# A layer norm's statistics chain moved from the start of the second dispatch into the end of the first attention

## The diff under test

The buffers of the statistics (`st`) move from the dispatch into the core, where they outlive a block. In slot 8 of the last sequence of the first attention (`leads_at`), VectorE runs the first eight operations of the chain for sequences 0 to 6, then the slot's two turn copies and its output addition, and then the remaining five operations; ScalarE takes the root at the end of the slot. The second dispatch (`led` is true) normalizes the first sequence at once, then runs the eighth sequence's chain, with the first sequence's low part between its eighth and ninth operation, and then normalizes the second sequence. The first dispatch (`led` is false) keeps its order.

```diff
--- before.py
+++ after.py
@@ -69,6 +69,8 @@
         self.gate = self.sb("gate", [P, E_MOE])
         self.biases = self.sb("biases", [P, E_MOE, HB + 1])
         self.sums = self.sb("sums", [P, B])
+
+        self.st = stats_buffers(self, None, "st")
 
         self.logit, self.prob, self.best = (self.sb(name, [HALF, 2, E_MOE]) for name in ("logit", "prob", "best"))
         self.neg, self.total, self.inv, self.pair_sum = (self.sb(name, [HALF, 2, 1])
@@ -264,9 +266,15 @@
             s_sum, s_lg, s_neg, s_exp, s_ix = sem("summed"), sem("logits"), sem("neg_max"), sem("exp"), sem("index")
         after = (B, B + 1, B + 2, B + 3)
 
+        ready = slice(0, TT * (B - 1))
+
         def ends_at(b, k, slot):
 
             return route and isinstance(b, int) and b == B - 1 and k == slot
+
+        def leads_at(b, k, slot):
+
+            return alibi and b == B - 1 and k == slot
 
         def rest_at(b, k):
 
@@ -590,6 +598,8 @@
                         v_copy(b, k)
                     if ends_at(b, k, PAIRS):
                         norm_root(core, act, st, slice(0, TT * HALF), s_var, s_root, 2)
+                    if leads_at(b, k, PAIRS):
+                        norm_root(core, act, core.st, ready, s_var, s_root, 2)
                     if ends_at(b, k, PAIRS + 1):
                         after_high(after[0])
                         after_high(after[1])
@@ -700,7 +710,17 @@
                     rest_low(0)
                 dve.wait_ge(s_rel, 16)
 
+                def turns_and_output(b, k):
+                    turn_copy(b, k - 1, 2)
+                    turn_copy(b, k - 1, 4)
+                    add_output(b, k - 3)
+
                 def slot(b, k, work):
+                    if leads_at(b, k, PAIRS):
+                        dve.wait_ge(s_stat, TT * (B - 1))
+                        norm_chain(core, dve, link, core.st, ready, s_var, s_root, 2, rms=True,
+                                   meanwhile=lambda: turns_and_output(b, k))
+                        return
                     if "S" in work:
                         for o in range(8):
                             shift(b, k, o)
@@ -772,7 +792,7 @@
         combine_t = sb("combine_t", [P, B, TT, T])
         half_inv = sb("half_inv", [P, NT])
         slots_hi, slots_lo = slots_of_pair(core.pair_hi), slots_of_pair(core.pair_lo)
-        dispatch(core, pre, w, spare, combine_t, slots_hi, slots_lo, half_inv)
+        dispatch(core, pre, w, spare, combine_t, slots_hi, slots_lo, half_inv, att is None)
         core.end_phase()
         expert_out = sb("expert_out", [P, B, E_SLOT, S_SLOT])
         slot_experts(core, pre, w, spare, slots_hi, slots_lo, expert_out, core.b1_t, core.b2_t)
@@ -791,7 +811,7 @@
                  w["w2"][e].rearrange("(k p) d -> p k d", p=P)).then_inc(done, 16)
 
 
-def dispatch(core, pre, w, spare, combine_t, slots_hi, slots_lo, half_inv):
+def dispatch(core, pre, w, spare, combine_t, slots_hi, slots_lo, half_inv, led):
 
 
 
@@ -810,7 +830,8 @@
         def sem(name):
             return core.sem(f"{pre}d_{name}")
 
-        st = stats_buffers(core, ctx, pre + "_st")
+        st = core.st
+        rest_tiles = slice(TT * (B - 1) if led else 0, NT)
         gammas, emb_hi, emb_lo = core.gammas, core.emb_hi, core.emb_lo
         z = sb("z", [P, 2, TT, D])
         z_kept = sb("z_kept", [P, 2, TT, D])
@@ -872,8 +893,6 @@
             @block.vector
             def _(dve):
                 start_at_one(dve, s_slc)
-                norm_chain(core, dve, Links(dve, s_chain), st, ALL, s_var, s_root, 1, rms=True)
-
                 def normed(b, s):
                     if not isinstance(b, int) or b > 1:
 
@@ -946,15 +965,21 @@
                     if "L" in work:
                         invert(b, s)
 
-                normed(0, 0)
-                zt_low(0, 0)
-                normed(1, 1)
+                link = Links(dve, s_chain)
+                if led:
+                    normed(0, 0)
+                    norm_chain(core, dve, link, st, rest_tiles, s_var, s_root, 1, rms=True,
+                               meanwhile=lambda: zt_low(0, 0))
+                    normed(1, 1)
+                else:
+                    norm_chain(core, dve, link, st, rest_tiles, s_var, s_root, 1, rms=True)
+                    normed(0, 0)
+                    zt_low(0, 0)
+                    normed(1, 1)
                 steps(step, dve.Fori)
 
             @block.scalar
             def _(act):
-                norm_root(core, act, st, ALL, s_var, s_root, 1)
-
                 def zt_high(b, s):
                     act.wait_ge(s_zm, b + 1)
                     if not isinstance(b, int) or b > 1:
@@ -987,7 +1012,12 @@
                         if "Z" in work and k == 0:
                             zt_high(b + 1, 1 - s)
 
-                zt_high(0, 0)
+                if led:
+                    zt_high(0, 0)
+                    norm_root(core, act, st, rest_tiles, s_var, s_root, 1)
+                else:
+                    norm_root(core, act, st, rest_tiles, s_var, s_root, 1)
+                    zt_high(0, 0)
                 steps(step, act.Fori)
 
             @block.tensor
```

## What the kernel has to compute

```python
x = x + 0.5 * _L0_ffn_ref(_layernorm(x), ...)   # first dispatch
x = x + _L0_attn_ref(_layernorm(x), ...)        # first attention
x = x + 0.5 * _L0_ffn_ref(_layernorm(x), ...)   # second dispatch

def _layernorm(x, axis=-1, eps=1e-05):
    m = jnp.mean(x, axis=axis, keepdims=True)
    v = jnp.var(x, axis=axis, keepdims=True)
    return (x - m) / jnp.sqrt(v + eps)

def _L0_ffn_ref(...):
    xn = rmsnorm(x, norm_gamma)
    sn = rmsnorm(slot_embeds, slot_norm_gamma)
    logits = jnp.einsum('bnd,esd->bnes', xn, sn)
    dispatch = softmax(logits, axis=1)
    combine = softmax(logits.reshape(b, n, e * s), axis=-1)
    slots = jnp.einsum('bnd,bnes->besd', xn, dispatch)
    ...
```

## The kernel as it stood

| | before |
|---|---|
| time, median of 3 runs | 2020.67 us (2020.53 to 2025.0) |
| time of the profiled execution | 2022.84 us |
| span of the profiled execution | 2020.7 us |
| PE busy | 1881.8 us (93%) |
| DVE busy | 1749.1 us (87%) |
| ACT busy | 1453.5 us (72%) |
| POOL busy | 149.7 us (7%) |
| mean granted TensorE clock | 0.978 |

### Profiler output for the unedited kernel

The page is one execution under the profiler, slowest core; times in us unless marked ns, Lnnn a source line. Parts: engine busy times, 40 slices in busy tenths (PEclk is TensorE's granted clock), DMA queues, the critical chain, the costliest instruction groups (busy, mean ns, idle before and its releaser), DMA issues. The chain is left out here.

```text
span 2020.7 us, 40902 instructions
## 1 busy us (share of the span) xinstructions
PE 1881.8 (93%) x13345; PEld 1477.1 (73%) x13345; DVE 1749.1 (87%) x5201; ACT 1453.5 (72%) x3817; POOL 149.7 (7%) x132
## 2 busy tenths in 40 slices
PE   4989889999999999979989796999999999999698
PEld 3877767777777777757878585677777777777477
DVE  6877699999999999967776797999999999999797
ACT  3547378888878888846564785788878888878597
POOL 0003210000000000000030332000000000000032
PEclk9999999999999999989999898999999999999899
DMA  2002100000000000000011230000000000000122
GB/s 70 1 1 62 52 19 4 12 6 7 12 7 6 12 4 9 1 22 1 0 56 40 84 84 27 9 4 12 9 4 12 7 6 12 7 6 1 43 84 84
DMA packets 68938, 45.50 MB, mean 23 GB/s; under 512 B 9280, under 2 KB 61584, under 8 KB 68752
## 3 DMA queue, kind: packets, MB, share of 16 engines
q1 hardware_dynamic: 68752, 43.15, 7.4%
HBM read 32.56 MB, written 2.10 MB: 17 GB/s over the span
## 5 line engine op out<-in xcount | busy, mean ns | idle before, releaser
L523 ACT ACTIVATE a_prob<-a_prob,a_neg_max 128x512 f32<-128x512 f32 (+3 forms) x1024 | 571.6, 562 | 220.2 <-DVE a_neg_max L617 220.2
L617 DVE CUSTOM_DVE_ANT_0 a_prob<-bank,a_rel 128x512 f32<-128x512 f32 (+3 forms) x1024 | 430.4, 486 | 0.1
L438 PE MATMUL bank<-ident,a_prob 128*128 128x128 f32 x2560 | 373.7, 277 | 10.6 <-ACT a_pt L528 4.6
L438 PEld LDWEIGHTS bank<-ident,a_prob 128*128 128x128 f32 x2560 | 290.2, 141 | 95.5 <-ACT a_pt L528 38.5
L646 DVE TENSOR_SCALAR a_prob<-a_prob,a_inv 128x512 f32<-128x512 f32 (+3 forms) x1024 | 314.8, 382 | 4.5
L455 PE MATMUL bank<-a_pt,a_v 128*64 128x512 f32 (+3 forms) x2048 | 304.0, 439 | 0.0
L455 PEld LDWEIGHTS bank<-a_pt,a_v 128*64 128x64 f32 x2048 | 135.9, 137 | 152.6 <-issue 119.1
L528 ACT COPY a_pt<-bank 128x512 f32<-128x512 f32 x384 | 218.4, 569 | 4.0 <-PE bank L438 4.0
L523 ACT ACTIVATION_READ_ACCUMULATOR a_prob<-a_prob,a_neg_max 128x1 f32 x1024 | 198.1, 193 | 0.0
L399 PE MATMUL bank<-a_k_pair,a_q_pair 64*128 64x512 f32 (+3 forms) x1024 | 181.7, 347 | 4.2 <-DVE a_k_pair L633 4.2
L624 DVE COPY a_pt<-bank 128x512 f32<-128x512 f32 x256 | 175.1, 684 | 5.7 <-PE bank L438 5.7
(11 more groups left out here) (301 smaller groups left out, 3731.4 us busy)
## 6 DMA issues: line engine op xcount, KB each, us to landing
t_w<-in_L_ffn_w SPq DMA_DIRECT2D x64, 256.0 KB, 3.3
early<-in_L_ffn_w SPq DMA_DIRECT2D x32, 256.0 KB, 3.0
a_xt_seq<-pair_hi SPq DMA_DIRECT2D x64, 64.0 KB, 1.8
a_xt_seq<-pair_lo SPq DMA_DIRECT2D x64, 64.0 KB, 1.9
x_tokens<-in_L_attn_x SPq DMA_DIRECT2D x4, 512.0 KB, 6.9
out<-x_tokens SPq DMA_DIRECT2D x8, 256.0 KB, 2.4
early<-in_L_attn_w_qkv SPq DMA_DIRECT2D x2, 512.0 KB, 4.6
a_wo<-in_L_attn_w_out SPq DMA_DIRECT2D x2, 512.0 KB, 4.5
```

Source lines behind the costliest of these rows:

```text
L438: ins = pe.transpose(turn_to[c][:, col:col + P], prob[:, ring, u, src:src + P], ident[:])
L523: nc.scalar.activation(tile, tile, ACT.Exp, bias=neg_max[:, ring, o:o + 1], scale=-1.0, accum_out=total[:, ring, o:o + 1]).then_inc(s_e, 1)
L617: nc.vector.tensor_tensor_reduce(out=prob[:, ring, u, at:at + size], in0=score_at(u, i), in1=rel[:, T - size:T], scale=-slope, scalar=-MAS ...
```

## Expected

No engine was taken as full where the change acts; the path is a hand-over. Of 3.39 us removed from the front about 1.9 stay gained, the drain costs nothing, the rest moves up: 2018.8 us, range 2016.2 to 2021.0.

## Timing with the edit

The kernel needs nearly the same time, 0.13% less.

With the change the kernel takes 2019.79 us (median of 20 runs, 2017.94 to 2022.55), against 2023.05 us before (median of 20 runs, the first three among them). The ratio is 0.9987, 95% interval [0.9981, 0.9993]: about 2.6 us faster (0.0013 x 2023), between 1.4 and 3.8 us; the medians lie 3.26 us apart.

What follows compares the result with a forecast made beforehand.

Steps and rivals of the forecast that it cites:

- The drain takes the chain of seven sequences for nothing: End of first attention: eight operations ahead of the root, about 2.1 us, fit VectorE's 2.08 us idle time at no cost.
- The table load fits in the drain; a second one in the front would cost: The 1.28 us load fits ScalarE's 3.06 us idle time; loaded again in the second dispatch's front, gain nearer 1.2 us.
- The front keeps the eighth chain ahead of the second turn, so 1.9 us of 3.39 are gained there: Second dispatch's start: TensorE's turn of the second sequence starts near 899.3 instead of 901.20 us; about 1.9 us stay gained.
- The rest moves up by that much: After the second turn, the rest of the kernel starts earlier by the same about 1.9 us.
- A longer low clock could make the kernel slower: TensorE, second dispatch: low level lasting another 10 us of matmuls costs about 4.6 us, giving 2023.4; slower by over 0.3%: 0.03.
- The time, 2018.8 us, within 0.3%: Whole kernel: 2018.8 us, range 2016.2 to 2021.0; chance 0.93 within 0.3%, 0.04 faster, 0.03 slower.

Runs made afterwards that it cites:

- the chain behind the second normalization: The changed kernel with the eighth sequence's chain moved behind the second sequence's normalization; 2018.72 us, ratio 0.9988 [0.9978, 0.9998] to the kernel before.

## Afterwards

### Why the prediction was right, and which term was mis-sized

The cause of the gain: most of a chain of small dependent VectorE operations no longer adds to the path from the barrier to TensorE's turn of the second sequence, which stands ahead of the first logits, and this path became 2.5 us shorter. From VectorE's first operation behind the barrier to that turn there were 8.09 us before and 5.59 us after. With TensorE kept busy by idle turns in both orders, so that the first turns took about the same time (1.12 and 1.02 us), it was 8.10 and 5.61 us, so these 2.5 us do not come from the different clocks of the first turns without idle turns (1.11 and 0.72 us). With the eighth sequence's chain put back ahead of the first normalization, while the other seven stayed in the drain, the turn came back to 7.57 us and the time to 2021.53 us, ratio 0.9997 [0.9986, 1.0008] to the kernel before. The whole change measured 0.9987 [0.9981, 0.9993], 2.6 us.

- *The drain takes the chain of seven sequences for nothing.* It did. I had estimated 2.1 us for the eight operations ahead of the root, in a hole of 2.08; they took 1.77 us (878.13 to 879.90), and the next turn copy still waited 0.40 us for TensorE.
- *The table load fits in the drain; a second one in the front would cost.* The square root's table was loaded once, at 881.34, in ScalarE's idle time, and not again in the front. There only the exponential's followed, at 896.19, ahead of its first use at 901.76, so the smaller gain of 1.2 us, foreseen for a second load, did not arise. The load's 1.28 us agree with the Trainium skill, page "ScalarE: Activation LUTs", section "What ACT_TABLE_LOAD costs", which has about 1283 ns.
- *The front keeps the eighth chain ahead of the second turn, so 1.9 us of 3.39 are gained there.* The mechanism held and the size was off: 2.50 us. From VectorE's first operation on, the first normalization, the eight operations, the low part, the five operations behind the root and the second normalization took 1.03, 1.80, 0.60, 0.99 and 1.17 us from start to start, where I had put 1.11, 2.1, 0.7, 1.3 and 1.11. The 2.1 us were 8/13 of the whole chain's 3.39, although ScalarE's root stands behind the eighth: in the trace before, the eight had taken 1.81 us (893.11 to 894.92). The five were taken from 32 columns and got shorter on 4. The chain shrinks little with the columns all the same: the whole of it took 2.86 us on 4 columns where it was put first, 3.39 on 32. What is paid is mostly the number of dependent steps. The page "VectorE: DVE Perf Modes" of the Trainium skill, section "The TRN2 errata — SBUF-src ops pay a fixed extra latency per instruction", says that a fixed cost weighs most on small operands; the operations here, 0.16 to 0.18 us on 4 columns where none waited and 0.18 to 0.21 on 28 but for the reciprocal's 0.33, agree.
- *The rest moves up by that much.* By the routed block the shift was 3.38 us in the two traces. Part of the surplus goes with TensorE's clock: with TensorE kept busy in both orders, the shift at the dispatch's last slot rows was 2.47 us, against 3.17 us without the idle turns. From there to the routed block it grew by another 0.77 us with them and 0.21 us without, for no cause that a run shows. Whether the change itself shortens the low stretch on average, or these two executions only met it so, is open.
- *A longer low clock could make the kernel slower.* TensorE's wait between the two turns grew, as foreseen, from 2.42 to 3.70 us, but the low stretch was not longer: in stretches of 3 us the clock was at full level from 902 on with the change, and at 0.50 until 905 before. What the low stretch costs in the total is not settled: with TensorE kept busy by idle turns, the old order took 2022.49 us, ratio 1.0000 [0.9989, 1.0011], though its trace was 1.22 us ahead by the routed block, and the new order 2017.62 us, ratio 0.9976 [0.9966, 0.9986].
- *The time, 2018.8 us, within 0.3%.* Measured 2019.79 us. I had taken 1.9 us from a median of three runs, 2020.67 us, where twenty gave 2023.05; the base was 2.38 us low and the drop between the medians, 3.26 us, was 1.36 us larger than my 1.9, and the two partly cancelled. That the time came out within 1 us of the forecast owes that much to luck.

### What to carry to other kernels

When a chain of tiny dependent operations opens a stage, count its steps, not its elements: taking seven eighths of the data out of it saved half a microsecond, hiding part of the rest behind another engine's hand-over brought two more. Find the event that releases the stage (here the second turn, not the first) and take off the path what stands ahead of it; once the next engine's own work comes last, as with the chain behind the second normalization, further moving brings little. Effects of 1 to 3 us in 2000 are read from one origin in both traces, as whole executions of one kernel here lie up to 7 us apart (2018.6 to 2025.63 us before).

### What the hardware showed that was not expected

A VectorE operation with two SBUF inputs waited for a GpSimd copy. The chain's third operation on 4 columns (L121, both inputs in SBUF) took 0.49 us (894.44 to 894.93) while GpSimd's copy of the first sequence ran from 894.30 to 894.91; with no copy running, in the kernel with the eighth chain put first, it took 0.17 us (timeline of that kernel):

```profile
893.38 0.17 DVE L121 TENSOR_TENSOR st_a<-tile_stats 128x4 f32<-128x4 f32 x1
```

With the chain behind the second normalization, GpSimd's copy of the second sequence met it again:

```profile
896.82 0.62 POOL L885 COPY s_z_kept<-s_z 128x512 f32<-128x512 f32 x1 [2.92 <-DVE s_z L903]
896.96 0.48 DVE L121 TENSOR_TENSOR st_a<-tile_stats 128x4 f32<-128x4 f32 x1
```

It ends with the copy both times, within 0.02 us. The Trainium skill, page "SBUF — State Buffer", section "SBUF: two separate sides", says that such a VectorE operation and a GpSimd operation that reads SBUF lock a shared port pair against each other for a whole instruction; these rows agree. The wait held up the rest of the chain, which stood on the path to the second turn; I estimate its cost there at 0.3 us (0.49 - 0.17).

TensorE's clock after a pause is not settled by the length of the pause alone: after the same 3.86 us of idle time the first four turns took 0.72 us in the changed kernel and 1.12 us in the one with the chain behind the second normalization.
